# Closing and projection of a four-layer network: inputs loaded first, weights' work earlier, last chunk tile by tile

**Trace summary.** One profiled execution on the slowest core, in us unless ns is written; L12 is line 12 of the kernel. 1 busy time (PEld: TensorE's weight loads), 2 busy tenths in 40 slices (PEclk: granted clock), 3 DMA queues, 4 the chain that ended last, 5 costly groups with the idle time before them and its releaser, 6 DMA issues. The chain is left out here.

```text
span 2154.7 us, 39274 instructions
## 1 busy us (share of the span) xinstructions
PE 1954.6 (91%) x12122; PEld 1437.5 (67%) x12122; DVE 1655.3 (77%) x4090; ACT 1344.7 (62%) x2922; POOL 1043.9 (48%) x1310
## 2 busy tenths in 40 slices
PE   6998596999999999589999999985796999999988
PEld 5887464766666668466666666675564666666668
DVE  5877866888888877658888788858467888888857
ACT  2223565777777765247777777744575777777753
POOL 1443123666766653206667556623024666766633
PEclk9999697999999999799999999997897999999999
DMA  5630168333333343477888888840465433333333
GB/s 146 195 121 20 48 213 278 108 118 118 118 118 118 118 152 110 143 274 209 250 257 245 246 248 250 269 155 21 137 225 193 133 118 118 118 118 118 118 118 118
DMA packets 248074, 339.38 MB, mean 158 GB/s; under 512 B 28694, under 2 KB 154780, under 8 KB 247868
## 3 DMA queue, kind: packets, MB, share of 16 engines
q1 hardware_dynamic: 247868, 336.86, 50.3%
HBM read 250.62 MB, written 102.91 MB: 164 GB/s over the span
## 5 line engine op out<-in xcount | busy, mean ns | idle before, releaser
L1722 POOL TENSOR_SCALAR at_row<-at_row,at_inv 128x769 f32<-128x769 f32 (+7 forms) x384 | 696.0, 1813 | 413.3 <-DVE at_inv L1878 411.8
L1921 ACT ACTIVATE at_row<-at_row,at_nmax 128x769 f32<-128x769 f32 (+7 forms) x768 | 594.5, 774 | 217.6 <-DVE at_nmax L1895 210.2
L1895 DVE CUSTOM_DVE_ANT_0 at_row<-at_s,bias,at_row 128x768 f32<-128x768 f32 (+7 forms) x768 | 614.4, 810 | 56.0 <-PE at_s L1826 35.4
L1838 PE MATMUL at_t<-ident,at_row 128*128 128x128 f32 x3456 | 530.6, 281 | 2.3 <-ACT at_pt L1916 1.5
L1838 PEld LDWEIGHTS at_t<-ident,at_row 128*128 128x128 f32 x3456 | 390.4, 142 | 206.1 <-issue 112.3
L1825 PE MATMUL at_s<-k_hh,q_hl 128*128 128x512 f32 (+3 forms) x1152 | 461.5, 401 | 33.7 <-SPq L1786 23.0
L1853 PE MATMUL at_o<-at_pt,v 128*64 128x256 f32 (+3 forms) x2688 | 454.8, 454 | 1.7 <-DVE at_pt L1733 1.7
L1826 PE MATMUL at_s<-k_lp,q_h 65*128 65x512 f32 (+3 forms) x1152 | 393.3, 353 | 0.0
L1916 ACT ACTIVATE at_pt<-at_t 128x512 f32<-128x512 f32 (+2 forms) x576 | 308.8, 536 | 117.1 <-PE at_t L1838 114.9
L1733 DVE COPY at_pt<-at_t 128x384 f32<-128x384 f32 (+3 forms) x576 | 281.0, 488 | 115.3 <-PE at_t L1838 114.3
L1853 PEld LDWEIGHTS at_o<-at_pt,v 128*64 128x64 f32 x2688 | 160.7, 136 | 161.2 <-issue 96.2
(11 more groups left out here) (256 smaller groups left out, 2807.4 us busy)
## 6 DMA issues: line engine op xcount, KB each, us to landing
q_dram<-o_in SPq DMA_DIRECT2D x76, 512.0 KB, 3.9
bias<-bands_dram SPq DMA_DIRECT2D x64, 512.0 KB, 5.9
q_hl<-q_dram SPq DMA_DIRECT2D x96, 256.0 KB, 4.2
q_hl<-q_dram SPq DMA_DIRECT2D x192, 128.0 KB, 3.1
bands_dram<-brow_dram SPq DMA_DIRECT2D x2, 8192.0 KB, 32.1
bias<-corners_dram SPq DMA_DIRECT2D x256, 64.0 KB, 4.8
bias<-in_fside SPq DMA_DIRECT2D x32, 448.0 KB, 4.2
q_h<-q_dram SPq DMA_DIRECT2D x48, 256.0 KB, 5.0
```

Of the source, the lines that this page charges most:

```text
L1722: return eng.tensor_scalar(cells(u), cells(u), inv[:, u % RING:u % RING + 1], None, ALU.mult)
L1838: last = eng.transpose(t_ps[m % NTR][:, c * P:(c + 1) * P], weights(u)[:, here:here + P], t["ident"][:])
L1895: eng.tensor_tensor_reduce(out=weights(u), in0=s_ps[u % 2][:, 0:width], in1=bt[:, lo:lo + width], scale=-1.0, scalar=null_cell(u)[:, 0:1], ...
L1921: eng.activation(cells(u), cells(u), ACT.Exp, scale=-1.0, bias=nmax[:, i:i + 1], accum_out=rsum[:, i:i + 1]).then_inc(s["exp"], 1)
```

**Timings so far.**

| what | value |
|---|---|
| time, median of 3 | 2155.71 us (2154.24 to 2156.84) |
| the profiled execution | 2156.53 us, span in its trace 2154.7 us |
| PE busy | 1954.6 us (91%) |
| DVE busy | 1655.3 us (77%) |
| ACT busy | 1344.7 us (62%) |
| POOL busy | 1043.9 us (48%) |
| mean granted TensorE clock | 0.949 |

**Reference program.**

```python
x = x + _L0_cond_ref(x, cond_64, ...)     # mixture of experts
x = x + _L1_cond_ref(x, mask, ...)        # attention, 16 heads of 64, relative bias
x = x + _L2_cond_ref(x, attn_bias, mask, ...)
x = x + _L3_cond_ref(x, mask, ...)        # as layer 1
return x                                  # (2, 1024, 256) float32

# the parts of an attention layer that the change touches
xn = ln(x, g_norm)
q = (xn @ Wq).reshape(b, n, HEADS, DIM_HEAD)   # 1024 columns; layers 1, 3 normalize q and k
kv = xn @ Wkv
...
out = out.transpose(0, 2, 1, 3).reshape(b, n, HEADS * DIM_HEAD)
return ln(out @ Wout, g_out)                   # the closing of a layer
```

**Modification.** In the closing: the next layer's inputs are loaded before the outputs of chunks 2 and 3; the weights' work begins at tile 5 instead of 11, its sums at tile 10, and the split of the key weights at tile 12 instead of behind tile 15; the last chunk is finished by VectorE tile by tile, with the gain folded into one instruction and the sum into another, and stored tile by tile. In the projection: the next x's high part stands ahead of a product's copy on ScalarE (layers 1 and 3), its low part ahead of the norms on VectorE, and the inverse norms of the last chunk's first half are placed otherwise.

```diff
--- before.py
+++ after.py
@@ -1445,8 +1445,10 @@
                         norms(chunk(g, 12), chunk(g, 12) == SPLIT)
                     if g == SPLIT * ITEMS + 8 and normed:
                         norms(SPLIT, False)
-                    if normed and inverted(g, 14) is not None:
+                    if normed and inverted(g, 14) is not None and inverted(g, 14) != SPLIT:
                         inverse_copy(inverted(g, 14))
+                    if normed and chunk(g, 9) is not None and chunk(g, 9) + 1 < NCH:
+                        x_high(chunk(g, 9) + 1)
                     if g <= N:
                         c, i, q = item(g - 1)
                         if i == VALUE:
@@ -1455,8 +1457,10 @@
                             key_copy(c)
                         elif normed:
                             query_copy(c, i, q)
-                    if chunk(g, 9) is not None and chunk(g, 9) + 1 < NCH:
+                    if not normed and chunk(g, 9) is not None and chunk(g, 9) + 1 < NCH:
                         x_high(chunk(g, 9) + 1)
+                    if normed and inverted(g, 14) == SPLIT:
+                        inverse_copy(SPLIT)
                     if chunk(g, 4) is not None:
                         values_out(chunk(g, 4))
                     for c, i in due(g, R_AT + 2 if normed else 1):
@@ -1575,15 +1579,19 @@
                 for g in range(1, LAST):
                     if chunk(g, 4) is not None:
                         null_logits(chunk(g, 4))
-                    if normed and inverted(g, 13) is not None:
+                    if normed and inverted(g, 13) is not None and inverted(g, 13) != SPLIT:
                         inverse(inverted(g, 13))
+                    if chunk(g, 9) is not None and chunk(g, 9) + 1 < NCH:
+                        x_low(chunk(g, 9) + 1)
                     for c, i in due(g, R_AT + 1) if normed else ():
                         if i == KEY:
                             key_norms(c)
                         else:
                             query_norms(c, i, c * NPAIR + i - 2)
-                    if chunk(g, 9) is not None and chunk(g, 9) + 1 < NCH:
-                        x_low(chunk(g, 9) + 1)
+                    if normed and inverted(g, 12) == SPLIT:
+                        inverse(SPLIT)
+                    if normed and inverted(g, 13) == SPLIT + 1:
+                        null_norms(SPLIT)
                     for c, i in due(g, R_AT + 2 if normed else 1):
                         if i == KEY:
                             key_low(c)
@@ -1593,7 +1601,7 @@
                         statistics(chunk(g, 1) + 1)
                     if chunk(g, 4) is not None and chunk(g, 4) + 1 < NCH:
                         standardize(chunk(g, 4) + 1)
-                    if normed and chunk(g, 16) is not None:
+                    if normed and chunk(g, 16) is not None and chunk(g, 16) != SPLIT:
                         null_norms(chunk(g, 16))
                 own.settle()
 
@@ -1989,13 +1997,15 @@
 
 def close_layer(nc, t, out, inputs):
 
-    WEIGHTS_AT = 11
+    WEIGHTS_AT = 5
+    SUMS_AT = 10
     coming = None if inputs is None else inputs[-1]
 
     names = ["o_hi", "o_lo", "n_tr", "n_copy", "y", "y_copy", "var", "std", "dve", "normal", "gained", "added", "stored", "null_mm", "null_in",
              "null_high", "null_low", "w_zero", "w_high", "w_low", "in0", "in1"] + WEIGHT_STEPS
     CT = 4
     NCH = NTT // CT
+    LAST = NTT - CT
     AHEAD, SLOTS = 2, 4
     with tensors(nc) as (sb, ps):
         space = weight_space(sb) if coming else None
@@ -2020,25 +2030,31 @@
             def y_of(n):
                 return y[:, n // CT % 2, n % CT, :]
 
-            def store(eng, c):
-                eng.wait_ge(s["added"], c + 1)
-                eng.dma_start(out[c // 2, (c % 2) * BANK:(c % 2 + 1) * BANK, :].rearrange("(t p) d -> p t d", p=P),
-                              t["x"][:, c * CT:(c + 1) * CT, :]).then_inc(s["stored"], 16)
+            def store(eng, added, n, tiles):
+                eng.wait_ge(s["added"], added)
+                at = n % NT * P
+                eng.dma_start(out[n // NT, at:at + tiles * P, :].rearrange("(t p) d -> p t d", p=P),
+                              t["x"][:, n:n + tiles, :]).then_inc(s["stored"], 16)
+
+            def order(n):
+                return NCH - 1 + n - LAST
 
             @block.sync
             def _(eng):
+                if inputs is not None:
+                    load_inputs(eng, t, *inputs)
                 eng.wait_ge(t["o_stored"], t["o_stored_n"])
                 for c in range(2, NCH):
                     eng.wait_ge(s["o_lo"], CT * (c - 1))
                     load_outputs(eng, t, s[f"in{c % 2}"], c)
-                if inputs is not None:
-                    load_inputs(eng, t, *inputs)
                 for n in range(2):
                     eng.wait_ge(s[f"in{n}"], 16)
                 if out is not None:
-                    for c in range(NCH):
-                        store(eng, c)
-                    eng.wait_ge(s["stored"], 16 * NCH)
+                    for c in range(NCH - 1):
+                        store(eng, c + 1, c * CT, CT)
+                    for n in range(LAST, NTT):
+                        store(eng, order(n) + 1, n, 1)
+                    eng.wait_ge(s["stored"], 16 * (NCH - 1 + CT))
 
             @block.scalar
             def _(eng):
@@ -2046,6 +2062,10 @@
                     at = slice(c * CT, (c + 1) * CT)
                     eng.wait_ge(s["var"], c + 1)
                     eng.activation(rstd[:, at], rstd[:, at], ACT.Sqrt).then_inc(s["std"], 1)
+
+                def last_std(n):
+                    eng.wait_ge(s["var"], order(n) + 1)
+                    eng.activation(rstd[:, n:n + 1], rstd[:, n:n + 1], ACT.Sqrt).then_inc(s["std"], 1)
 
                 def high(n):
                     c = n // CT
@@ -2074,6 +2094,8 @@
                         high(n + AHEAD)
                     eng.wait_ge(s["n_tr"], n + 1)
                     eng.activation(nwt[:, n % 2, :], nps[n % 2][:, 0:P], ACT.Copy).then_inc(s["n_copy"], 1)
+                    if n - 2 >= LAST:
+                        last_std(n - 2)
                     if n:
                         y_copy(n - 1)
                     if n % CT == 1 and n > CT:
@@ -2087,8 +2109,9 @@
                             high_weights(eng, t, s, n - WEIGHTS_AT - KD)
                     if coming == 3 and n == WEIGHTS_AT + 1:
                         null_root(eng, s, space)
+                last_std(NTT - 2)
                 y_copy(NTT - 1)
-                std(NCH - 1)
+                last_std(NTT - 1)
 
             @block.tensor
             def _(eng):
@@ -2155,13 +2178,19 @@
                     for n in range(c * CT, (c + 1) * CT):
                         last = eng.tensor_scalar(y_of(n), y_of(n), mv[:, n, 0:1], rstd[:, n:n + 1], ALU.subtract, ALU.mult)
                     last.then_inc(s["normal"], 1)
-                    if c == NCH - 1:
-                        eng.wait_ge(s["normal"], c + 1)
-                        eng.wait_ge(s["added"], c)
-                        half = y[:, c % 2, :, :]
-                        own.step(eng.tensor_tensor(half, half, gain_out[:].unsqueeze(1).to_broadcast([P, CT, D]), ALU.mult))
-                        own.settle()
-                        eng.tensor_tensor(t["x"][:, at, :], t["x"][:, at, :], half, ALU.add).then_inc(s["added"], 1)
+
+                def last_gain(n):
+                    own.settle()
+                    eng.tensor_scalar(rstd[:, n:n + 1], mv[:, n, 1:2], EPS, None, ALU.add).then_inc(s["var"], 1)
+                    own.step(eng.scalar_tensor_tensor(y_of(n), y_of(n), mv[:, n, 0:1], gain_out[:], ALU.subtract, ALU.mult))
+
+                def last_add(n):
+                    eng.wait_ge(s["std"], order(n) + 1)
+                    own.step(eng.reciprocal(rstd[:, n:n + 1], rstd[:, n:n + 1]))
+                    own.settle()
+                    eng.wait_ge(s["added"], order(n))
+                    eng.scalar_tensor_tensor(t["x"][:, n, :], y_of(n), rstd[:, n:n + 1], t["x"][:, n, :], ALU.mult, ALU.add
+                                             ).then_inc(s["added"], 1)
 
                 def null_weights():
 
@@ -2190,6 +2219,10 @@
                         statistics(n - 1)
                     if n and n % CT == 0:
                         variances(n // CT - 1)
+                    if n - 1 >= LAST:
+                        last_gain(n - 1)
+                    if n - 2 >= LAST:
+                        last_add(n - 2)
                     if n % CT == 1 and n > CT:
                         close(n // CT - 1)
                     if coming and n == WEIGHTS_AT:
@@ -2198,14 +2231,15 @@
                         key_gains(eng, own, t)
                     if coming == 3 and n == WEIGHTS_AT + 2:
                         null_key(eng, own, t, s, space)
-                    if coming and n >= NTT - KD:
```

(19 more changed lines are left out.)

**Forecast.** Work behind TensorE's last product in each closing was taken to count in full. Savings of 4.5 (layer 1), 5.5 (layer 2), 2 (last closing) and 4 us (projections) sum to 16: from 2155.7 to 2139.7 us, range 2131 to 2148.

**Outcome.** The kernel needs nearly the same time, 0.34% less.

| | before | after |
|---|---|---|
| time, median | 2158.17 us (2154.24 to 2161.97, 6 runs) | 2149.99 us (2147.17 to 2154.74, 6 runs) |
| ratio to before | | 0.9966, 95% interval 0.9951 to 0.998 |
| the profiled execution, span | 2154.7 us | 2150.3 us |

The account below looks back on a forecast made before the run.

Parts of the forecast that it names:

- What stands behind TensorE's last product counts in full, so layer 1's closing saves 6 us: Layer 1's closing: moving the weights' work out of its 11.9 us tail saves 6 us, 4.5 us after VectorE's cost.
- The tails would shrink to 5 to 6 us: All closings: the time from TensorE's last product to VectorE's last sum becomes 5 to 6 us; layer 1's was 11.9.
- VectorE, nearly full, would cost 1.5 us in layer 1's closing: Layer 1's closing: VectorE makes low parts later while GpSimd's moved products run, taking 1.5 us off the 6 us saved.
- Layer 2's closing would gain 5.5 us: Layer 2's closing: same form as layer 1's with a heavier wait for GpSimd, so 5.5 us saved.
- The tile-by-tile finish would wait for GpSimd's sum of chunk 2, with some 5 us of short steps behind it: Closings' ends: the first sum waits until GpSimd adds chunk 2, then some eight short VectorE steps take about 5 us.
- The last closing would gain 2 us: Last closing: under 1 us from its tail and some 1.5 us from the smaller last store, counted as 2 us.
- The projections would gain 4 us: Projections of layers 1 and 3: placing the next x's low part first saves 2 us each, 4 us in all.
- The strongest way to a slower kernel: VectorE's late low parts in tiles 5 to 12 and later projection copies hold TensorE: 2161 us; slower given 0.03.

**Why the kernel gained 7 us and not 16.**

**The main cause.** The forecast was 16 us: 4 from the projections and 12 from the closings. The new order in the projections alone, with the closings of before, took 0.9975 of the time before, 5.4 us less; the whole change took 0.9966, 7.3 us less. The closings gave back what they gained. Measured from a copy that ScalarE makes early in every closing (`cl_null_high`) to VectorE's last sum into x, layer 1's closing took 59.9 us before and 60.1 after, layer 2's 58.9 and 58.6, the last one 53.1 and 52.6. The tails behind TensorE shrank by 6.5 and 4.5 us in layers 1 and 2, and TensorE's last product came 6.7 and 4.2 us later.

**What set the end: VectorE's own chain, before the change as after.** The forecast took the tail behind TensorE's last product for time that a better order gives back. But before the change VectorE was busy in 41.05 of the last 42.16 us of layer 1's closing and waited only 0.4 us in them; the tail was work that it had not come to yet. Moving a part of that work forward on the same engine leaves its end nearly where it was: in a run that moved it and finished the last chunk in one piece as before, layer 1's closing fell by 0.7 us. (In layer 2's last 41 us it waited 2.9 us, 2.5 of them for GpSimd's products.)

```profile
838.50:880.66 42.16, 29.87 (x247) 29.11 (x245) 41.05 (x59) 16.95 (x35) 29.43 (x13) 0.92 0.20 71
```

The columns are the stretch, its length, the busy times of TensorE's matmuls and weight loads, of VectorE, ScalarE and GpSimd, then the granted clock, the share of the DMA engines and GB/s. That TensorE's end did not set the closing's is shown by a run: with ScalarE's roots of the last tiles put behind its copies of y, TensorE ended 2.2 and 1.3 us sooner in layers 1 and 2, and VectorE's last sum came at the same time (60.1 and 58.6 us).

**Why TensorE came later: VectorE had no time to give in the tiles to which the work was moved.** VectorE makes the low part that each tile's product waits for. In layer 1's closing, in the 34 us that begin 12 us behind `cl_null_high`, it was busy 31.4 us before the change (first line) and 31.4 after (second), an operation that is held for GpSimd counted as busy:

```profile
832.72:866.72 34.00, 33.57 (x280) 33.01 (x279) 31.38 (x50) 19.93 (x38) 19.14 (x7) 1.00 0.32 105
```

```profile
830.22:864.22 34.00, 33.19 (x270) 32.08 (x268) 31.36 (x47) 19.64 (x37) 24.09 (x10) 1.00 0.19 63
```

GpSimd had 19.1 us of passes in them before and 24.1 after. So the moved work pushed the low parts back. Counted from `cl_null_high`, and with tiles numbered from 0, that of tile 8 was done at 22.2 us instead of 19.5, that of tile 11 at 32.3 instead of 28.1, and that of the last tile at 47.6 instead of 44.1. The timeline after the change, in layer 1's closing:

```profile
836.63 2.71 DVE L742 TENSOR_SCALAR bias<-bias,in_gain 128x192 f32<-128x192 f32 x2
836.71 2.51 POOL L2251 TENSOR_TENSOR cl_y<-cl_y,gain_out 128x1024 f32<-128x1024 f32 x1 [29.00 <-DVE cl_y L2179]
839.26 1.21 DVE L2159 TENSOR_TENSOR cl_ol<-bias,cl_oh 128x1024 fp32r<-128x1024 f32 x1
...
842.82 6.59 POOL L733 TENSOR_TENSOR lw_prod<-bias,lw_k0n 128x1024 f32<-128x1024 f32 x2
844.29 2.87 DVE L2159 TENSOR_TENSOR cl_ol<-bias,cl_oh 128x1024 fp32r<-128x1024 f32 x1
847.75 1.68 DVE L2171 TENSOR_SCALAR cl_rstd<-cl_mv 128x4 f32<-128x4 f32 x1
...
863.67 2.17 DVE L2159 TENSOR_TENSOR cl_ol<-o_in,cl_oh 128x1024 fp32r<-128x1024 f32 x1
...
866.62 0.20 ACT L2068 ACTIVATE cl_rstd<-cl_rstd 128x1 f32<-128x1 f32 x1 [4.02 <-DVE cl_rstd L2184]
866.73 0.37 ACT L2084 ACTIVATE cl_y<-cl_y 128x256 f32<-128x256 f32 x1
867.24 0.55 PE L240 MATMUL cl_y<-wo_h,cl_oh 128*128 128x256 f32 x1 [3.42 <-ACT cl_y L2084]
```

The moved gain of the key weights (L742) meets GpSimd's pass and takes 2.71 us instead of the 0.54 it took before, with the low part of tile 8 behind it. While GpSimd makes the moved products, a low part takes 2.87 us instead of 1.21, and an addition on 4 columns 1.68 us (0.17 when it is free); before the change such long operations stood at other tiles, beside other passes.

In layer 1 TensorE had slack for all of these but the last. Its one long wait, 3.42 us, stands in front of the last tile: the low part of that tile ends late, VectorE's addition for tile 12 stands behind it, ScalarE waits 4.02 us for that addition to take the root, and its copy of y, which TensorE needs, stands behind the root. Then the last tile ran at a granted clock of 0.53 and took 5.7 us instead of 3.3 (1.00 before). So the 6.7 us are 0.8 us up to tile 14, 3.4 us of waiting and 2.4 us of slower clock behind the wait. In layer 2 the low part of tile 8 took 3.40 us beside GpSimd's sum; TensorE waited 1.97 us for it and ran the tile at a granted clock of 0.66, 1.6 us longer, which is most of the 4.2 us.

**What GpSimd's passes cost.** On top of a variant in which VectorE's last sums have a semaphore of their own and ScalarE's roots stand behind its copies, leaving out GpSimd's multiplication by the gain for 12 of 16 tiles, with nothing changed on VectorE, shortened the three closings by 3.7, 4.6 and 1.7 us, and VectorE's busy time by 3.8 and 4.6 us in layers 1 and 2. That shows that GpSimd's passes lengthen VectorE's chain and with it the closing. The moved passes in particular were not left out in a run. That they hold VectorE as well is read from the rows: with the multiplications gone, the low part of tile 8 in layer 1 took 3.38 us beside the moved products instead of 1.2, and TensorE waited 1.95 us for it.

The Trainium skill, page "SBUF — State Buffer", section "Who interferes with whom", says that VectorE and GpSimd share one pair of SBUF ports under an exclusive lock: where VectorE's instruction has two inputs in SBUF and GpSimd's reads SBUF, the one that issues second waits for the whole instruction of the other. The trace agrees: a sum of two SBUF tiles that took 0.48 us alone took 2.42 us and ended 0.3 us behind GpSimd's pass.

**Point by point.**

- *What stands behind TensorE's last product counts in full, so layer 1's closing saves 6 us*: the tail shrank by 6.5 us, but the closing did not, since VectorE's chain and not TensorE's end set it.
- *The tails would shrink to 5 to 6 us* was right for layer 1 (5.4) and for the last closing (5.2, from 5.7); layer 2 kept 7.5.
- *VectorE, nearly full, would cost 1.5 us in layer 1's closing* is the term that failed. TensorE came 6.7 us later there, and the closing gained nothing. The forecast named the danger, then priced it by a guess instead of by the rows: the low parts of 2.9 and 3.4 us beside GpSimd stood in the trace before. Of the 6.7 us, up to 2.2 belong to ScalarE's roots of the last tiles, which stand ahead of its copies: with the roots behind the copies TensorE waited 2.07 us instead of 3.42 and ended 2.2 us sooner, at another clock too. The clock is in part luck: with a wait of 2.06 us in another execution the last tile was granted 1.00 and TensorE ended 3.7 us sooner. Neither moved VectorE's last sum by more than 0.3 us.
- *Layer 2's closing would gain 5.5 us* failed in the same term: 0.3 us, with TensorE 4.2 us later.
- *The tile-by-tile finish would wait for GpSimd's sum of chunk 2, with some 5 us of short steps behind it* was right: a wait of 2.25 us and 4.5 us of steps in layer 1. In layers 1 and 2 the finish is no gain. With the last chunk finished in one piece as before and the weights' work moved, those closings took 59.2 and 57.8 us, 0.9 and 0.8 us less than with the whole change and 0.7 and 1.1 us less than before it. The wait itself costs little: with a semaphore of its own for these sums the wait was gone and each closing 0.3 us shorter, since the first sum was then held by GpSimd's pass for as long.
- *The last closing would gain 2 us*: 0.5 us at VectorE's last sum and 1.2 us in the store behind it, 1.7 us.
- *The projections would gain 4 us*: right, 5.4 us by the time of the kernel with their new order alone (2.8 to 7.8), 4.4 us by TensorE's stretches in its trace. TensorE's three waits for the next x's low part, 4.6 us in layer 1, are gone. The products themselves end more than that sooner, 82.6 instead of 88.1 us behind the first in layer 1, but the norms of the last chunk then take 18.3 instead of 15.0 us behind them: TensorE waits 5.5 us instead of 1.4 for ScalarE's copies of the inverse norms, and 2.9 instead of 5.0 for VectorE. The new place of those inverse norms was not tried by itself.

The strongest way to a slower kernel, VectorE holding TensorE by as much as the tails give, is near to what happened in the closings, though there TensorE's lateness came along with VectorE's full chain and did not set the end; that ScalarE's later copies would hold the projections as well did not happen.

The sum, from the two profiles: +0.2, -0.3 and -0.5 us in the closings, -1.2 in the last store and -5.0 in the projections (-2.2 and -2.8) are 6.8 us, beside 7.3 us (4.3 to 10.6) by the times. The two profiled executions themselves differ by 4.4 us, with layer 2's attention, which the change leaves alone, 2.8 us longer in the one after it.

**What to carry to other kernels.**

Work that stands in a tail is not time gained when it is moved: before moving it, ask whether the engine that does it had any idle time ahead of the tail (here 0.4 us of waits in 42), and whether it feeds the engine that you take for the pacing one, with the durations that its operations have beside GpSimd's and not alone. Where an engine waits on a semaphore for another's pass, look whether the two would exclude one another anyway; here taking a wait of 2.3 us away gave 0.3 us, and leaving passes out gave 1.7 to 4.6 us. And measure a stage from a mark inside it that both kernels share: the closings repeated to 0.02 us that way, while whole times moved by several us.

**What the runs showed of the hardware that was not expected.**

- VectorE's statistics ran at their usual 0.43 us inside a GpSimd pass, while operations with two SBUF tiles were held to its end (1.65 us for 0.48, 2.42 for 0.48, 2.87 for 1.21), and even an addition on 128x4 elements took 1.68 us for 0.17. The Trainium skill, page "SBUF — State Buffer", section "SBUF: two separate sides", names VectorE's operations with two SBUF inputs and those in a two-port mode as the ones that take the lock; the statistics, with one input, agree with that. The addition has one input too, so by the page it would be in a two-port mode, which no run here shows.
- GpSimd's passes of 128x1024 elements took 2.3 to 2.5 us where VectorE was idle or held as they began, and 3.3 to 3.4 us where one of VectorE's low parts was running.
- The granted clock at a closing's start differed from execution to execution: in the 5 us that begin 4.4 us behind layer 1's first closing matmul it was 1.00 before and 0.88 after, and `cl_null_high` came 10.8 and 11.9 us behind the closing's start. In the profiled executions of before and of after that copy came anywhere from 10.7 to 12.2 us behind the start, in one closing or another.
- A wait of TensorE could cost more than its length. Behind the wait of 3.42 us the next 2.8 us were granted 0.50, the lower of the two levels (1.2 GHz), and the last tile 0.53. Behind waits of 2.07 and 2.06 us at the same place in two other executions the last tile was granted 0.65 in one and 1.00 in the other, and TensorE ended at 52.6 and 51.0 us.
